# Read-out products of a delta-rule scan laid out with two tokens interleaved

## The diff under test

The buffer `products` is indexed (ring, value n, key k, token s) in place of (ring, token s, value n, key k). The two tokens of a pair are now neighbours in memory. TensorE's moving operand for one k was 128 elements with a step of 16 elements; it is now 64 runs of two neighbouring elements, with 32 elements from run to run. VectorE and GpSimd write every second element where they wrote neighbouring ones. The sum in PSUM has the token innermost, and ScalarE's copy reads it in that order. Numbers of instructions, elements, buffers and waits are as before.

```
-    products = q[:, :, :, :].rearrange("p g d t -> p (g d t)").rearrange("p (r s n k) -> p r s n k", r=2, s=2, k=HD)
+    products = q[:, :, :, :].rearrange("p g d t -> p (g d t)").rearrange("p (r n k s) -> p r n k s", r=2, s=2, k=HD)
...
             for k in range(HD // 2 * half, HD // 2 * (half + 1)):
-                ins = pe.matmul(o_sum[n % 2].rearrange("p (s n) -> p s n", s=2), ident[:, :],
-                                products[:, n % 2, :, :, k], start=(k == 0), stop=(k == HD - 1))
+                ins = pe.matmul(o_sum[n % 2].rearrange("p (n s) -> p n s", s=2), ident[:, :],
+                                products[:, n % 2, :, k, :], start=(k == 0), stop=(k == HD - 1))
...
             act.wait_ge(sem("o_summed_pair"), n + 1)
-            act.copy(o[:, :, :, 2 * n:2 * n + 2], o_sum[n % 2].rearrange("p (s g d) -> p g d s", s=2, g=CG)
+            act.copy(o[:, :, :, 2 * n:2 * n + 2], o_sum[n % 2].rearrange("p (g d s) -> p g d s", s=2, g=CG)
                      ).then_inc(sem("o_made"), 1)
...
-            dve.tensor_tensor(products[:, n % 2, j % 2, 0:DIRECT * HD, :].rearrange("p (g v) k -> p g v k", g=DIRECT),
+            dve.tensor_tensor(products[:, n % 2, 0:DIRECT * HD, :, j % 2].rearrange("p (g v) k -> p g v k", g=DIRECT),
                               S[j % 2][:, 0:DIRECT, :, :], bcast(qt[:, j, 0:DIRECT, :], 2, HD), ALU.mult
                               ).then_inc(sem("q_made"), 1)
...
-            pool.tensor_tensor(products[:, n % 2, j % 2, DIRECT * HD:CG * HD, :], Sc[j % 2],
+            pool.tensor_tensor(products[:, n % 2, DIRECT * HD:CG * HD, :, j % 2], Sc[j % 2],
                                bcast(qt[:, j, DIRECT, :], 1, HD), ALU.mult).then_inc(sem("q_copy_made"), 1)
```

## The computation

```
# q, k: silu of a projection, k normalised; a, beta: gates
def step(S, inp):
    qt, kt, vt, at, bt = inp
    Sd = at[..., None, None] * S
    u = vt - jnp.einsum('bhk,bhkv->bhv', kt, Sd)
    Sn = Sd + bt[..., None, None] * kt[..., None] * u[:, :, None, :]
    o = jnp.einsum('bhk,bhkv->bhv', qt, Sn)
    return (Sn, o)
S0 = jnp.zeros((b, h, hd, hd), x.dtype)
_, o = jax.lax.scan(step, S0, (q, k, v, a, beta))
o = o * jax.lax.rsqrt(jnp.mean(o * o, -1, keepdims=True) + EPS)
```

## Where the time went without the edit

| | |
|---|---|
| median of 3 runs | 1424.85 us |
| the profiled execution, its own time | 1427.18 us |
| its span | 1425.2 us |
| mean granted clock of TensorE | 0.953 |
| TensorE matmul busy | 1268.6 us (89%) |
| VectorE busy | 788.2 us (55%) |
| ScalarE busy | 531.5 us (37%) |
| GpSimd busy | 464.6 us (33%) |
| L1477, read-out matmuls | 226.2 us, 992 records |
| L1467, state matmuls | 124.4 us, 256 records |
| L1823, key product, VectorE | 128 x 690 ns |
| L1856, reduction, VectorE | 64 x 1353 ns |
| L1831, query product, VectorE | 62 x 953 ns |
| L1930, outer product, GpSimd | 64 x 1927 ns |
| L1925, link product, GpSimd | 63 x 311 ns |
| L1899, query product, GpSimd | 0.73 us each |

### Profiler output for the unedited kernel

One profiled execution on the slowest core, in us unless ns is written; L12 is line 12 of the kernel. 1 busy time (PEld: TensorE's weight loads), 2 busy tenths in 40 slices (PEclk: granted clock), 3 DMA queues, 4 the chain that ended last, 5 costly groups with the idle time before them and its releaser, 6 DMA issues. The chain is left out here.

```text
span 1425.2 us, 25953 instructions
## 1 busy us (share of the span) xinstructions
PE 1268.6 (89%) x9667; PEld 1022.5 (72%) x9667; DVE 788.2 (55%) x1721; ACT 531.5 (37%) x1318; POOL 464.6 (33%) x635
## 2 busy tenths in 40 slices
PE   7999994999999999873999999999589999978975
PEld 5666673888999999621777778777477777756753
DVE  4666666111121221798666666665467777642587
ACT  3554541121112121544444444343134444434456
POOL 0111111232333331544555455554122121101465
PEclk9999996999999999996999999999799999999985
DMA  4111102998888883790000000000200004006721
GB/s 144 31 46 46 35 13 74 354 369 316 323 316 335 316 324 133 194 267 2 1 1 1 0 1 0 1 1 1 78 12 11 11 9 182 2 1 253 220 73 60
DMA packets 82717, 162.31 MB, mean 114 GB/s; under 512 B 42977, under 2 KB 61537, under 8 KB 76577
## 3 DMA queue, kind: packets, MB, share of 16 engines
q1 hardware_dynamic: 63776, 114.44, 23.6%
q0 software_dynamic: 10224, 44.05, 8.0%
q10 hardware_dynamic: 8592, 2.16, 0.7%
HBM read 134.28 MB, written 26.35 MB: 113 GB/s over the span
## 5 line engine op out<-in xcount | busy, mean ns | idle before, releaser
L1477 PEld LDWEIGHTS banks<-chain_q,ident 128*128 128x128 f32 x992 | 202.8, 204 | 39.3 <-issue 24.2
L1477 PE MATMUL banks<-chain_q,ident 128*128 128x128 f32 x992 | 226.2, 394 | 0.0
L936 PE MATMUL banks<-rowsT,w_up 128*128 128x128 f32 x1716 | 201.2, 278 | 0.3 <-DMA w_up<-in_up_w 0.3
L936 PEld LDWEIGHTS banks<-rowsT,w_up 128*128 128x128 f32 x1716 | 198.0, 195 | 0.6 <-DMA w_up<-in_up_w 0.5
L1467 PE MATMUL banks<-xT_d,ident 128*128 128x512 f32 x256 | 124.4, 607 | 32.0 <-POOL xT_d L1930 28.1
L1611 ACT ACTIVATE banks<-banks,rate 128x256 f32<-128x256 f32 x252 | 100.6, 445 | 131.5 <-DVE made L1823 128.6
L1930 POOL TENSOR_TENSOR xT_d<-kb,ys 128x1024 f32<-128x1024 f32 x64 | 123.3, 1927 | 3.1 <-DVE ys L1856 3.0
L1823 DVE TENSOR_TENSOR made<-banks,ka 128x512 f32<-128x512 f32 x128 | 87.8, 690 | 58.2 <-PE banks L1467 52.7
L950 PE MATMUL banks<-w_down,hT 128*128 128x256 f32 x468 | 107.5, 379 | 0.6 <-DVE res L1115 0.6
L1105 DVE TENSOR_TENSOR hT<-banks,silu 64x128 f32<-64x128 f32 x39 | 11.0, 282 | 166.7 <-ACT silu L993 166.7
L1467 PEld LDWEIGHTS banks<-xT_d,ident 128*128 128x128 f32 x256 | 48.5, 197 | 68.7 <-issue 29.9
(11 more groups left out here) (330 smaller groups left out, 2381.7 us busy)
## 6 DMA issues: line engine op xcount, KB each, us to landing
w_up<-in_up_w SPq DMA_DIRECT2D x39, 1408.0 KB, 5.9
w_down<-in_down_w POOLq DMA_DIRECT2D x39, 768.0 KB, 4.9
inter<-res_x SPq DMA_DIRECT2D x16, 512.0 KB, 2.8
back<-inter SPq DMA_DIRECT2D x15, 512.0 KB, 3.9
patches<-in_patches SPq DMA_DIRECT2D x16, 384.0 KB, 3.3
f<-in_f SPq DMA_DIRECT2D x6, 1024.0 KB, 11.7
ys<-token_rows SPq DMA_DIRECT2D x16, 256.0 KB, 2.9
xn_rows<-xn_all SPq DMA_DIRECT2D x16, 128.0 KB, 1.7
```

Source lines behind the costliest of these rows:

```text
L936: ins = pe.matmul(out[:, m * P:(m + 1) * P], w[:, c, m * P:(m + 1) * P], x[:, c, :], start=(c == 0), stop=(c == 1))
L1477: ins = pe.matmul(o_sum[n % 2].rearrange("p (s n) -> p s n", s=2), ident[:, :], products[:, n % 2, :, :, k], start=(k == 0), stop=(k == HD ...
```

## Timing with the edit

Run time went down by 7.3%.

The changed kernel takes 1322.45 us (median of 4 runs, 1318.50 to 1332.58), against 1427.19 us for the kernel before (median of 4). The ratio is 0.9267, with a 95% interval of 0.9200 to 0.9334: 105 us off, where 75 were forecast. The profiled execution took 1322.82 us, with a span of 1320.8 us at a mean granted clock of 0.951.

What follows compares the result with a forecast made beforehand. The prediction took TensorE to bound the token loop at 5.21 us, then VectorE at about 4.05: 61 x (5.21 - 4.05) = 71 us, plus about 4 us from the last read-outs, so 1424.85 - 75 = 1350 us, range 1338 to 1380.

Steps and rivals of the forecast that it cites:

- What bounds the loop: Token loop of the delta layer: TensorE sets the pace, 5.21 us a token, with no idle time between its matmuls.
- What the stride costs: TensorE's read-out records: one element in every 16 doubles their time; runs of two bring 228 ns to 117 ns.
- The writes with a step of two cost nothing: VectorE and GpSimd in the token loop: writing every second element was expected to cost nothing.
- The next pace: Token loop after the change: VectorE's 3.77 us of operations with a short wait sets about 4.05 us a token.
- The added wait of 0.28 us: VectorE's turn in the token loop: a short wait on top of 3.77 us of operations, giving about 4.05 us.
- TensorE as the next limit: TensorE's token after the change: 1.78 us less, leaving about 3.4 to 3.8 us, with VectorE's 4.05 us the pace.
- The number of tokens and the tail: 61 tokens of the loop gain 71 us; read-outs after the last state matmul shrink by about 4 us.

## Looking back

### Why the prediction was right in the cause and wrong in the size

The main cause of the 105 us is TensorE's read of its moving operand, the products that it streams through. A read-out record took 228 ns with single fp32 elements 64 bytes apart and 122 ns with runs of two neighbours, near the 116 ns of contiguous records in the same trace. That took TensorE's token from 5.21 to 3.50 us, its pace where VectorE had less to do, and VectorE then holds the plain token at 3.52. With only TensorE's read changed to runs of two and all writers as before, the read-out's busy time fell from 226.2 to 120.9 us and the loop from 330.2 to 231.8 us, the 232.1 us of the whole change to within 0.4. With only the writes changed the two stayed at 226.2 us and 330.0 us.

**What bounds the loop: right.** The forecast said that TensorE alone set the token of 5.21 us. It fell to 3.52 us when only TensorE's read was changed.

**What the stride costs: right.** A record was to go from 228 to 117 ns; it went to 122. The forecast drew on the Trainium skill, SBUF — State Buffer, Door 1, by which two hits on a 16-byte line keep full bandwidth. The runs here agree: a layout without runs, whose slice is single elements with a step of 8 bytes, streamed at 123 ns a record, and the step of 64 bytes at 228 ns. No step between the two was run, so they do not show that 16 bytes is the limit.

**The writes with a step of two cost nothing: right.** With only the writes changed VectorE's query product took 954 ns, and 953 with neighbouring elements; GpSimd's took 729 ns, and 0.73 us.

**The next pace: wrong, and this is the step that failed.** The forecast took VectorE's stretch in one token, from the start of its key products to the end of its query product, 3.77 us, as its work, added 0.28 us of waits, and set the new token at 4.05 us. It is 3.52. The 0.53 us between them is 32 us over 61 tokens; the kernel came out 28 us below the forecast of 1350. Two terms were mis-sized:

- The stretch was not all work. In it the pair of key products took 1.47 us; each is 0.69 us and back to back the pair takes 1.28. The other 0.19 us was VectorE waiting for TensorE to finish the second half of the state, in the middle of what the timeline shows as one row. When TensorE got faster, that wait went with it. It came back, 1.48 us, as soon as a third of VectorE's query product was left out and TensorE was the later one again.
- The added wait of 0.28 us does not exist. After the change the reduction starts 0.09 us after the key products end, and the query product and the next key products each start 0.08 us before the end of the operation ahead of them (the reduction from 693.47 for 1.35 us, the query product from 694.74). So a turn is 3.52 us from start to start, and less than the sum of its parts, 1.28 + 1.35 + 0.96 = 3.59.

The hidden wait can be read in the timeline of the kernel before, 700 to 718 us. TensorE's state matmuls of that token and the pair of key products:

```profile
703.96 1.90 PE L1467 MATMUL banks<-xT_d,ident 128*128 128x512 f32 x4
...
705.12 1.47 DVE L1823 TENSOR_TENSOR made<-banks,ka 128x512 f32<-128x512 f32 x2
```

The state matmuls end at 705.86. The pair ends at 706.59, so its second product, 0.69 us long, starts at 705.90, just after them.

The right number stood in the trace of the kernel before. There TensorE's read-out matmuls start only at 674.45 us, while VectorE does all its work of a token from about 667 us on. VectorE's timeline of that kernel, 666 to 674 us:

```profile
667.48 1.28 DVE L1823 TENSOR_TENSOR made<-banks,ka 128x512 f32<-128x512 f32 x2
668.85 1.35 DVE L1856 TENSOR_REDUCE ys<-made 128x64 f32<-128x1152 f32 x1
670.12 0.96 DVE L1831 TENSOR_TENSOR chain_q<-banks,q_by_time 128x768 f32<-128x768 f32 x1
671.00 1.28 DVE L1823 TENSOR_TENSOR made<-banks,ka 128x512 f32<-128x512 f32 x2
```

That is 3.52 us a token (667.48 to 671.00), the pace after the change. Together with the forecast's 4 us for the read-outs at the end it gives 61 x (5.21 - 3.52) + 4 = 107 us, where 105 were measured; with 4.05 it gave 75.

**TensorE as the next limit: not seen as one.** The forecast gave TensorE's new token a span of 3.4 to 3.8 us and then let VectorE decide. Both engines stand at the same place. With half of TensorE's read-out left out the plain token stayed at 3.52 us; with a third of VectorE's query product left out it stayed at 3.51; with both left out it fell to about 3.27. In the 16 tokens that also hold sums of squares TensorE is still alone: 4.18 us after the change, 3.52 with half of its read-out left out.

**The number of tokens and the tail: right to about 2 us.** The forecast counted 61 tokens, which at the measured token times is 61 x 1.69 = 103 us. The loop gave 98.1, because its first few tokens took the same time in both kernels, 3.52 us each in three of them, and another 3.4 us came behind the last reduction in TensorE's last turns before the last state matmul. The read-outs after the last state matmul were to give about 4 us; they went from 7.14 to 3.74 us and gave 3.4.

### What to carry to other kernels

Look at the step of a matmul's moving operand before anything else when its records cost twice those of the same shape elsewhere; here, in fp32, a layout in which the elements come in pairs 4 or 8 bytes apart cured it, and VectorE and GpSimd wrote it with a step of two at no cost. When the pacemaker gets faster, the pace of the next engine is its turn from start to start in a stretch where it isn't held up, which the ramp at the start of the same loop often shows; a merged row longer than its count times the mean of one holds a wait. Before building on the new pace, relieve each candidate alone and both together.

### What the runs showed that was not expected

- A step of 8 bytes without any run (123 ns a record) is as good as runs of two (122 ns), so the layout could have kept the two tokens apart.
- TensorE and VectorE end up level, 3.50 and 3.52 us a token: cutting either alone gives at most 0.01 us in the plain tokens, cutting both gives 0.25 us.
- Summed squares in a token's turn cost the same before and after: 5.88 - 5.21 = 0.67 us and 4.18 - 3.52 = 0.66 us. After the change TensorE alone sets those tokens: with half of its read-out left out they fell to 3.52 us.
